# Two transformer blocks on one core: the 18 values of a head divided into 16 and 2 on their way to the score stack

### Which function is being tuned?

```python
# block 0 (layer norm, modulation, gate; then an MLP of the same form)
q, k, v = (qkv[:, :, 0], qkv[:, :, 1], qkv[:, :, 2])          # n t h d, d = 18
attn = softmax(einsum('nthd,ntkd->nthk', q * scale, k))       # over the heads of one token
out = einsum('nthk,ntkd->nthd', attn, v)
# block 1 (rms norm, modulation, tanh gate; then an MLP)
q, k = rmsnorm(q, qg, 18), rmsnorm(k, kg, 18)                 # per head
attn = softmax(einsum('bhqd,bhkd->bhqk', q * 18 ** -0.5, k))  # over the tokens of one head
o = einsum('bhqk,bhkd->bhqd', attn, v)
```

### What does the change do?

q and k lie in the row tile as 16 values x 8 heads for each of two blocks of heads and each side, and then the other two values of all heads. Units 0 and 1 of the transposes now hold 16 values of all 16 heads, on 128 partitions; unit 2 holds the remaining two values of q and k on 64 partitions, with one half's columns. A large transfer goes from 128 partitions to 16 rows of the stack. Each of the remaining rows is a transfer of its own, from 16 partitions to one row; there are twelve of them where six small ones were. The copies, the norm and the sums of squares follow the new layout.

```diff
-BH = 7
-BLK = BH * DH
-TAILH = H - 2 * BH
-TAIL = BLK - TAILH * DH
+BH = H // 2
+DM = 16
+DR = DH - DM
+REST = 4 * P
...
-STACK_DMAS = 12
+STACK_DMAS = 6 + 6 * DR
...
-                hi = qk_hi[0:BLK, side, :, :].rearrange("p a t -> p (a t)").bitcast(F32)
-                lo = qk_lo[0:BLK, side, :, :].rearrange("p a t -> p (a t)").bitcast(F32)
+                hi = qk_hi[:, side, :, :].rearrange("p a t -> p (a t)").bitcast(F32)
+                lo = qk_lo[:, side, :, :].rearrange("p a t -> p (a t)").bitcast(F32)
                 for r, part in zip((0, 1, 2) if side == 0 else (0, 2, 1), (hi, hi, lo)):
                     if part is lo:
                         sp.wait_ge(qklo_done, made)
-                    to = stack[DH * r:DH * r + DH, B.par, side, 0:2 * BH, :].rearrange("d (h a) t -> d h (a t)", a=2)
+                    to = stack[DM * r:DM * r + DM, B.par, side, :, :].rearrange("d (h a) t -> d h (a t)", a=2)
                     sp.dma_start(to.bitcast(F32), part).then_inc(stack_in[B.par], 16)
 
-            def stack_tail(B, free):
+            def stack_rest(B):
...
+                for part in (qk_hi, qk_lo):
+                    if part is qk_lo:
+                        sp.wait_ge(qklo_done, made)
+                    for side in range(2):
+                        for r in range(3):
+                            if (r == (2 if side == 0 else 1)) == (part is qk_lo):
+                                for e in range(DR):
+                                    row = 3 * DM + DR * r + e
+                                    sp.dma_start(stack[row:row + 1, B.par, side, :, :].bitcast(F32),
+                                                 part[REM * side + H * e:REM * side + H * e + H, 2, 0, :].bitcast(F32)
+                                                 ).then_inc(stack_in[B.par], 16)
...
-                        full = H if layer == 0 else 2 * BH
-                        stack_rows(st.a, 0, st.c.n * H + full if st.has_c else 0)
+                        stack_rows(st.a, 0, st.c.n * H + H if st.has_c else 0)
                         stack_rows(st.a, 1, 0)
...
-                        stack_tail(st.a, st.c.n * H + H if st.has_c else 0)
+                        stack_rest(st.a)
...
-                act.activation(qk_row[:, t, side * D:(side + 1) * D], ps[:, bank, 0:D], ACT.Copy
-                               ).then_inc(row_done, 1)
+                made = ps[:, bank, 0:D].rearrange("p (b x) -> p b x", b=2)
+                act.activation(qk_row[:, t, 2 * P * side:2 * P * (side + 1)].rearrange("p (b x) -> p b x", b=2),
+                               made[:, :, 0:P], ACT.Copy)
+                act.activation(qk_row[:, t, REST + REM * side:REST + REM * (side + 1)].rearrange(
+                    "p (d h b) -> p b d h", d=DR, b=2), made[:, :, P:].rearrange("p b (d h) -> p b d h", d=DR),
+                    ACT.Copy).then_inc(row_done, 1)
```

More of the change, by code:

```diff
@@ L153, in build @@
         gains = sb("gains", [P, 4])
-        qk_gain = sb("qk_gain", [P, 2, 2])
+        qk_gain = sb("qk_gain", [P, 2, 3])
+        ss_rem = sb("ss_rem", [P, NT, 2 * H])
         neg_half = sb("neg_half", [P, NT])
@@ L230, in build @@
         of_unit = lambda bank, m: ps[:, bank, :].rearrange("p (a c r) -> p a c r", a=2, r=2)[:, :, :, m - window(m)]
+        of_side = lambda tile, unit: (tile[:, unit, :, :].rearrange("p a t -> p (a t)") if unit < 2
+                                      else tile[0:2 * REM, 2, 0, :])
         v_rows = sq[:, :].rearrange("p (t d) -> p t d", t=NT)
@@ L354, in stack_rows @@
                         sp.wait_ge(qklo_done, made)
-                    to = stack[DH * r:DH * r + DH, B.par, side, 0:2 * BH, :].rearrange("d (h a) t -> d h (a t)", a=2)
+                    to = stack[DM * r:DM * r + DM, B.par, side, :, :].rearrange("d (h a) t -> d h (a t)", a=2)
                     sp.dma_start(to.bitcast(F32), part).then_inc(stack_in[B.par], 16)
-            def stack_tail(B, free):
+            def stack_rest(B):
                 made = B.n * 3 + 3
-                wait(sp, st_ps, free)
                 sp.wait_ge(qkhi_done, made)
[L363 to L372, removed]
+                for part in (qk_hi, qk_lo):
[9 more added lines that the diff above has]
+                                                 ).then_inc(stack_in[B.par], 16)
             def max_row(B, half):
@@ L512, in qk_norm @@
                 m = B.n - NB
-                pool.wait_ge(rs_chain, (m + 1) * 12)
+                pool.wait_ge(rs_chain, (m + 1) * 13)
                 for side in range(2):
-                    row = qk_row[:, t, side * D:side * D + 2 * BLK].rearrange("p (b d h) -> p b d h", b=2, d=DH)
-                    r = rs[:, t, side * H:side * H + 2 * BH].rearrange("p (b h) -> p b h", b=2)
+                    row = qk_row[:, t, 2 * P * side:2 * P * (side + 1)].rearrange("p (b d h) -> p b d h", b=2, d=DM)
+                    r = rs[:, t, side * H:(side + 1) * H].rearrange("p (b h) -> p b h", b=2)
                     for b in range(2):
                         pool.tensor_tensor(row[:, b, :, :], row[:, b, :, :],
[L519 to L522, removed]
+                                           r[:, b, :].unsqueeze(1).to_broadcast([P, DM, H // 2]), ALU.mult)
+                    row = qk_row[:, t, REST + side * REM:REST + (side + 1) * REM].rearrange("p (d h b) -> p d h b", d=DR, b=2)
+                    last = pool.tensor_tensor(row, row, r.rearrange("p b h -> p h b").unsqueeze(1)
+                                              .to_broadcast([P, DR, H // 2, 2]), ALU.mult)
                 last.then_inc(norm_done, 1)
             def qk_low(B, unit):
-                rows = BLK
                 pool.wait_ge(qkhi_done, B.n * 3 + (unit + 1))
-                pool.tensor_tensor(qk_lo[0:rows, unit, :, :], qk_y[0:rows, unit, :, :],
-                                   qk_hi[0:rows, unit, :, :].bitcast(F32), ALU.subtract).then_inc(qklo_done, 1)
+                pool.tensor_tensor(of_side(qk_lo, unit), of_side(qk_y, unit), of_side(qk_hi, unit).bitcast(F32),
+                                   ALU.subtract).then_inc(qklo_done, 1)
             def o_low(B, g):
@@ L669, in heads_out @@
                 wait(act, qklo_done, B.n * 3 - 2 + unit if isinstance(B.n, int) else B.n * 3 + (unit - 2))
[L670 to L678, removed]
+                rows, cols, bank = (P, 2 * TOK, BANK_A[unit % 2]) if unit < 2 else (2 * REM, TOK, BANK_A[0])
+                act.activation(of_side(qk_y, unit), ps[0:rows, bank, 0:cols], ACT.Copy,
+                               scale=qk_gain[0:rows, B.layer, unit:unit + 1]).then_inc(qky_done, 1)
             def v_out(B, t):
@@ L915, in head_sums @@
                     wait(dve, norm_done, m * NT)
[L916 to L922, removed]
+                dve.tensor_reduce(ss[:, t, :].rearrange("p (c h) -> p c h", c=4),
+                                  sq[:, 0:REST].rearrange("p (c d h) -> p c h d", c=4, d=DM), AX.X, ALU.add)
+                rest = sq[:, REST:REST + 2 * REM].rearrange("p (s d h b) -> p d s h b", s=2, d=DR, b=2)
+                last = dve.tensor_tensor(ss_rem[:, t, :].rearrange("p (s b h) -> p s h b", s=2, b=2),
+                                         rest[:, 0], rest[:, 1], ALU.add)
                 last.then_inc(ss_done, 1)
@@ L935, in link @@
                         head_max(*between.pop(0))
-                    dve.wait_ge(rs_chain, m * 12 + chain[0])
+                    dve.wait_ge(rs_chain, m * 13 + chain[0])
+                link(dve.tensor_tensor(ss[:, :, :], ss[:, :, :], ss_rem[:, :, :], ALU.add))
                 link(dve.tensor_scalar(ss[:, :, :], ss[:, :, :], EPS1 * EPS1, None, ALU.max))
@@ L958, in qk_high @@
                         dve.wait_ge(stack_in[other], stack_count(B, -1))
-                dve.tensor_copy(qk_hi[0:rows, unit, :, :], qk_y[0:rows, unit, :, :]).then_inc(qkhi_done, 1)
+                dve.tensor_copy(of_side(qk_hi, unit), of_side(qk_y, unit)).then_inc(qkhi_done, 1)
             def head_max(B, h):
@@ L1095, in _ @@
             dve.memset(qk_gain[:, 0, 0:1], float(DH) ** -0.5)
+            dve.memset(qk_gain[0:REM, 0, 2:3], float(DH) ** -0.5)
+            dve.memset(qk_gain[REM:2 * REM, 0, 2:3], 1.0)
             dve.memset(qk_gain[:, 0, 1:2], 1.0).then_inc(gain_set, 1)
@@ L1099, in _ @@
             dve.tensor_copy(qk_gain[:, 1, 0:1], gains[:, 2:3])
+            dve.tensor_copy(qk_gain[0:REM, 1, 2:3], gains[0:REM, 2:3])
+            dve.tensor_scalar(qk_gain[REM:2 * REM, 1, 2:3], gains[REM:2 * REM, 3:4], float(DH) ** 0.5, None, ALU.mult)
             dve.tensor_scalar(qk_gain[:, 1, 1:2], gains[:, 3:4], float(DH) ** 0.5, None, ALU.mult).then_inc(gain_set, 1)
@@ L1195, in heads_transpose @@
                 bank = BANK_A[unit % 2]
[L1196 to L1200, removed]
+                rows = P if unit < 2 else 2 * REM
+                for half in range(2 if unit < 2 else 1):
+                    lo = 2 * P * unit + half * P if unit < 2 else REST
                     for t in range(NT):
```

### What does the profiler show before the change?

How to read it: one execution, slowest core, us unless ns; L and a number is a source line. 1 busy time by engine, 2 the same in 40 slices (tenths; PEclk the granted TensorE clock), 3 DMA queues, 4 the chain that set the end, 5 groups by cost and what they waited for, 6 DMA issues and landing times. The chain is left out here.

```text
span 1049.5 us, 15414 instructions
## 1 busy us (share of the span) xinstructions
PE 817.5 (78%) x5592; PEld 711.9 (68%) x5592; DVE 514.5 (49%) x1167; ACT 387.2 (37%) x901; POOL 397.1 (38%) x479
## 2 busy tenths in 40 slices
PE   2686797887977967799983567877977686789997
PEld 0346686776876847799982445666856564689997
DVE  3354524524423435455656456666765453445552
ACT  2122533423423354223422236445654455222321
POOL 8122313313212114555556215534542311355653
PEclk9798988988988988899995579889988897699999
DMA  7535225225134150000200232123213303000002
GB/s 244 183 69 97 62 37 97 50 48 97 37 61 89 21 141 12 7 7 12 85 2 22 45 75 63 31 57 74 49 27 74 75 2 136 6 7 7 12 7 96
DMA packets 67740, 61.00 MB, mean 58 GB/s; under 512 B 37864, under 2 KB 52712, under 8 KB 67408
## 3 DMA queue, kind: packets, MB, share of 16 engines
q1 hardware_dynamic: 67664, 60.01, 24.1%
HBM read 26.14 MB, written 4.76 MB: 29 GB/s over the span
## 5 line engine op out<-in xcount | busy, mean ns | idle before, releaser
L1412 PE MATMUL ps<-hs,big 128*128 128x256 f32 (+1 forms) x1008 | 130.5, 288 | 7.8 <-POOL hs L507 6.4
L1412 PEld LDWEIGHTS ps<-hs,big 128*128 128x128 f32 (+1 forms) x1008 | 127.0, 197 | 9.1 <-issue 8.0
L965 DVE TENSOR_REDUCE mx<-ps 128x2 f32<-128x512 f32 x128 | 85.7, 687 | 88.6 <-PE ps L1212 88.3
L711 ACT ACTIVATE prob<-ps 128x512 f32<-128x512 f32 x128 | 76.2, 597 | 130.2 <-PE ps L1267 130.1
L1166 PE MATMUL ps<-wqkv,hs 128*128 128x288 f32 (+1 forms) x672 | 114.6, 329 | 9.8 <-DVE hs L902 3.3
L533 POOL TENSOR_TENSOR o_lo<-o_y,o_hi 128x256 fp32r<-128x256 f32 x64 | 48.0, 750 | 196.0 <-DVE o_hi L984 196.0
L1236 PE MATMUL ps<-big 97*128 97x256 f32 x256 | 81.5, 456 | 50.4 <-DMA big<-negmax_tok 50.1
L1425 PE MATMUL ps<-big,g_hi 128*128 128x288 f32 x576 | 119.1, 301 | 1.8 <-issue 1.8
L1166 PEld LDWEIGHTS ps<-wqkv,hs 128*128 128x128 f32 (+1 forms) x672 | 107.2, 217 | 15.0 <-ACT y L647 5.8
L780 ACT ACTIVATE g_y<-ps 128x256 f32<-128x256 f32 x144 | 54.9, 384 | 166.6 <-PE ps L1412 159.6
L703 ACT ACTIVATE prob<-ps 128x256 f32<-128x256 f32 x128 | 49.0, 384 | 160.2 <-PE ps L1236 154.9
(11 more groups left out here) (109 smaller groups left out, 1487.9 us busy)
## 6 DMA issues: line engine op xcount, KB each, us to landing
big<-qk_hi SPq DMA_DIRECT2D x64, 252.0 KB
big<-qk_lo SPq DMA_DIRECT2D x32, 252.0 KB
ada_w<-in_ada_w SPq DMA_DIRECT2D x2, 2976.0 KB, 10.4
gate<-gates_scratch SPq DMA_DIRECT2D x32, 144.0 KB, 3.3
stage<-in_w SPq DMA_DIRECT2D x6, 576.0 KB, 7.5
stage<-in_wqkv SPq DMA_DIRECT2D x6, 432.0 KB, 6.8
stage<-in_w SPq DMA_DIRECT2D x6, 432.0 KB, 4.3
x_sb<-in_x SPq DMA_DIRECT2D x4, 576.0 KB, 8.3
```

The costliest lines, as they stand in the source:

```text
L711: act.activation(prob[:, h % (2 * GH), :, :].rearrange("p a t -> p (a t)"), ps[:, BANK_ST[h % 2], :], ACT.Exp).then_inc(exp_done, 1)
L965: dve.tensor_reduce(mx[:, :, h], ps[:, BANK_MAX[h % 2], :].rearrange("p (a t) -> p a t", a=NT), AX.X, ALU.max).then_inc(max_done, 1)
L1412: ins = pe.matmul(ps[:, BANK_F1[m % 3], 0:TOK], w1[0:rows, b, cols], hs[0:rows, B.par, a, :], start=(n == 0), stop=(n == len(passes) - 1))
```

### How long did it take before?

| what | before |
|---|---|
| time, median of 3 runs | 1052.61 us (1051.66 to 1054.73) |
| profiled execution: its own time, span | 1051.26 us, 1049.5 us |
| busy: TensorE, VectorE, ScalarE, GpSimd | 817.5, 514.5, 387.2, 397.1 us |
| TensorE waits for the first-layer maxima | 50.1 us, 8 times |
| TensorE waits for the stack's lo rows, second layer | 49.8 us, 8 times |
| large stack transfers, 252 KB | 64 of hi, 32 of lo |
| small stack transfers, 36 KB | 64 of hi, 32 of lo |
| v to memory, v back: median from issue to landing | 3.4 us, 5.4 us |

### What was expected?

It took the DMA engines that carry the stack transfers, not their bytes, as the bound. With 30 us won in the first layer, 7 us lost in the second and a microsecond or two from vector work, it predicted 1031 us, between 1010 and 1053.

### What happened to the run time?

The kernel now needs 9.1% more time.

| what | before | after |
|---|---|---|
| time, median | 1053.13 us (4 runs) | 1148.57 us (4 runs; 1146.32 to 1154.39) |
| ratio to before, 95% interval | | 1.0914 (1.0867 to 1.0962) |
| span of the profiled execution (after: its own time 1146.32 us) | 1049.5 us | 1144.5 us |
| TensorE busy | 817.5 us | 820.9 us |
| begins: the first product on a stack, first layer | 71.97 us | 81.12 us |

The kernel is 95 us slower, and TensorE has as much to do as before. The last three rows of the table say where the time went: 9 us were lost before the first product on a stack, 35 us more (44 in all) by the first such product of the second layer, and 53 us more until the last stack of that layer. Behind that, nothing more was lost. Of the first 9 us, 3.8 were gone before the first stack transfer was issued (at 58.8 us, against 55.0).

What follows compares the result with a forecast made beforehand.

Steps and rivals of the forecast that it cites:

- 30 us won in the first layer: First layer, TensorE's wait for the maxima: about 4.3 us less, seven times, after the later transfer of v.
- 7 lost in the second: Second layer, stack transfers: later start and eighteen issues for twelve use up the faster drain; about 1 us lost per batch.
- one or two won in vector work: Vector work gets smaller with the new layout, which gives a microsecond or two.
- The engines as the limit: Large stack transfers: nine of 16 DMA engines set the rate; sixteen take about 7 us instead of some 12.6.
- The maxima of the first layer: First layer: the row of maxima, queued behind the large transfers, lands at 208.4 instead of 213.9, 5.5 us less.
- Twelve small transfers: First layer: twelve tail issues take 8.5 to 10 us where six took 5.0, so v's transfer starts 4 us later.
- The wait for sixteen heads: Second layer: stack transfers start near 680.3 instead of 677.5, waiting for all sixteen heads' scores, not fourteen.
- faster drain: Second layer: quicker large transfers offset the later start and added issues; last landing near 694.9 against 694.0.
- The rival named: Queue's issue time is the limit, v is late, second layer loses 3 us per batch: 1070 us; chance of slower 0.16.

### Why was the prediction wrong?

The forecast was 1031 us, 22 less than before; the kernel took 1148.6, 95 more. (The forecast's own terms, 30 us won in the first layer, 7 lost in the second and one or two won in vector work, add up to about 1028.)

The main cause of the slowdown is where the rows lie. A stack transfer is limited by the partitions that it writes, after the change and, as the kernel before with its large transfers spread over sixteen engines shows (109 to 125 GB/s still), ahead of it. The changed kernel writes 16 neighbouring rows at 109 to 117 GB/s once its queue is full (18 rows went at about 120) and then six neighbouring single rows at 34 to 38 GB/s. With the rows of the large transfers laid two partitions apart, and the rest of the changed kernel as it is, the rate went to 238 to 253 GB/s in one batch of the second layer, and the kernel from 1148.6 to 1032.3 us. (That layout also moved the third repetition to the upper half of the stack; moved up with its rows still side by side, the kernel took 1139.7 us.)

- **The engines as the limit.** The forecast read a DMA share of 0.59 with TensorE idle as nine busy engines of sixteen, and reckoned that sixteen would bring the same bytes in 7 us instead of 12.6. This is the step that failed. The nine and the sixteen fit what was measured: the share rose to 1.08, and the number of packets below 512 B by 2,880, which is what one closing packet for each engine of a transfer gives. The inference was not. The kernel before with only 16 of the 18 rows in its large transfers had its share at 1.05 and still moved 109 to 125 GB/s. A busy share tells how long packets are in the engines, not that the engines hold them up: the mean packet went from 60 to 95 ns with the change, and to 56 ns with the large rows two apart, where the share was 1.06 at 253 GB/s. The Trainium skill (SBUF — State Buffer, "Door 1: The DMA port swizzle (why `[64,N]` ≈ `[32,N]`)") has four neighbouring partitions (0 to 3, 4 to 7 and so on) share one of 16 ports, at 27.2 GB/s each; an estimate from it is 109 GB/s for the changed kernel's 16 neighbouring rows and 122 for 18, of which four fall to the fullest port. The traces agree: 109 to 117 GB/s, and about 120.
- **The maxima of the first layer.** They were to come 5.5 us earlier. They came 2.9 us later after their issue (11.0 us against 8.1), for they stand in the queue behind the large transfers, which were no faster. The single rows issued right behind them have a part too: laid four apart, they leave a wait for the maxima of 7.4 to 9.2 us in seven batches, where the changed kernel has 9.6 to 11.5 and the kernel before 6.7 to 7.4.
- **Twelve small transfers.** The forecast priced them by their issue, 0.7 to 0.83 us each, and had the last one land 1.2 us after the last issue. The issues were cheaper, 0.63 us each. The landing was what cost: twelve transfers of 16 KB at 34 to 38 GB/s, so that the stack was ready 9.9 us behind the last issue. With the same twelve issues writing 16 partitions each, the kernel took 1106.9 us; with single rows laid four apart, 1106.4. Both take 42 us off the changed kernel.
- **The wait for sixteen heads.** In the second layer the transfers now wait for sixteen heads' scores and not for fourteen. The 2.9 us a batch were seen, and a faster drain was to use them up. Alone in the kernel before, the wait costs 15 us (1070.0 us). With no faster drain it remained.
- **The rival named.** Slower through the queue's issue time, 1070 us: right in direction, wrong in mechanism, since in the changed kernel neither the issues nor the transfer of v held anything up: the stack landed 9.9 us behind its last issue, and the product that reads v waited for no transfer (the forecast had taken 1.2 us a batch off for it).

Most of the 95 us stands in TensorE's idle time. The eight waits for the stack in the second layer grew from 49.8 to 105.9 us and the eight for the maxima in the first from 50.1 to 73.1, together 79 us; 3.8 us more were a later first issue, which runs of either kernel show.

By cause the 95 us were shared out only in part: 42 us go with the single rows and 15 us with the wait for sixteen heads, if these two simply add. The rest, some 38 us, goes with what remains of the change. The rate of 109 in place of 120 GB/s, for 1.57 MB in place of 1.55 per batch, is about 1.5 us in each batch, some 23 in 15 batches (an estimate from those rates); how much of the remainder is later starts, and how much TensorE's lower clock behind longer waits, is open. Nor need the shares add: with only the large rows laid two apart, single rows and wait stayed as they were and the kernel gained 116 us, more than it had lost.

### What carries over to other kernels?

When a transfer within on-chip memory is slow, look at the rows that it writes before counting engines: here a rate that stayed while the engines' share rose meant that they waited on the rows written. Laying rows two partitions apart, which costs no instruction, more than doubled the rate here, and the order of contraction rows is free so long as both operands share it and unused rows hold zeros, as they do here. A transfer that is cheap to issue can be dear to land, so price the drain of the queue as well as its issues.

### What did the runs show of the hardware?

- Sixteen rows two apart came in at 217 to 273 GB/s, mostly about 235, in the stretches of 2 us in which the engines were full of stack transfers, both layers together; 16 side by side gave 109 to 125 in the stretches shown, and up to 173 in the first 2 us of a batch. The Trainium skill (SBUF — State Buffer, "Door 1: The DMA port swizzle (why `[64,N]` ≈ `[32,N]`)") would give eight ports for one such transfer, 218 GB/s as an estimate; the measurement is mostly higher. That the next transfer in the queue, which may write other ports, already overlaps is a reading that no run here parts.
- Single rows at 48 to 53 crawled at 34 to 38 GB/s, and six rows four apart kept 118, though each transfer had one row as its only goal. Were each transfer over before the next began, the distance between their rows could make no difference; so transfers that follow each other in the queue overlap when their rows lie apart.
- The issue of a stack transfer took 0.59 to 0.61 us after the change, for 256 KB as for 16 KB, and 0.75 to 0.89 before (medians by line of the kernel). In the run that cut only the large transfers of the kernel before to 16 rows, these took 0.60 to 0.61 and the small ones, with 18 rows still, 0.76 to 0.84.
- A stall in front of a product has a second price. In one batch of the first layer, after a wait of 6.9 us before and of 9.8 us after, TensorE's granted clock is 0.50 (1.2 GHz) and the next group of 14 products takes 3.55 us; with the large rows two apart the wait was 1.2 us, the clock stayed at 1.00 and the same group took 2.13 us.
